# A transformer block on one core: the attended values lie 64 bytes further in SBUF

## The chip, the cores and the metric

The kernel runs on one core of a Trainium2 chip. The metric is the device time of one execution in microseconds. Before the change three runs took 2884.43, 2884.76 and 2886.27 us, with the median at 2884.76.

## What is computed

The input x is 32 sequences of 256 tokens with 256 features, and the context is 32 sequences of 256 tokens with 192 features. All is float32. The block has three parts, each with a layer norm in front and a residual behind it:

```python
h = layernorm(x);  x = attention(h, h,   sa_wq, sa_wk, sa_wv, sa_wo) + sa_bo + x   # 16 heads of 64
h = layernorm(x);  x = attention(h, ctx, ca_wq, ca_wk, ca_wv, ca_wo) + ca_bo + x
h = layernorm(x);  p = h @ ff_w1 + ff_b1                                            # 256 -> 2048
out = (p[..., :1024] * gelu(p[..., 1024:])) @ ff_w2 + ff_b2 + x
```

attention is softmax(q k' / 8) v for each head, and its heads side by side, the *attended values* (1024 features), are multiplied by wo to give 256 features.

## The kernel before

One batch is one sequence. There are 64 attention batches (32 of self attention, then 32 of cross attention), and then 32 batches of the feed-forward. x goes through DRAM between the parts.

Every product of two matrices is made in float32r, with both operands split into a high part and a remainder, and three of the four partial products are added up in PSUM: high x high, high x low, low x high (`three`, line 585, and `product`, line 589, whose matmul is line 591). The first operand of `nc.tensor.matmul(dst, a, b)` is stationary: it is loaded into the array by a LDWEIGHTS instruction ahead of the matmul. The second is moving: it is streamed through. In a trace's row the moving operand stands first: `unit_ps<-w_hi,a_hi` has w_hi moving and a_hi loaded.

An attention batch goes through four steps (`STEP_UNITS`, line 49). In each, TensorE makes the scores of two pairs of heads (`scores`, line 594), then a few *units* through three banks of PSUM, and then the product of probabilities and values for an earlier step (`attend`, line 608). The units are "qk" (queries and keys of a pair of heads: weights loaded, hT moving, 256 columns, 12 matmuls for a head pair's queries and keys together, 11 in cross attention), "v" (values: hT loaded, weights moving, 512 columns, 5 or 6 matmuls), and "wo" (half of the output projection of the batch before: attended values loaded, weights moving, 24 matmuls of 256 columns). In cross attention the second "wo" unit is split: its first 12 matmuls are issued ahead of the two "qk" units of its step and its last 12 behind them (`around` in the loop over the steps).

The attended values are the tiles a_hi and a_lo. In attention ScalarE writes a_hi from PSUM (`attended_hi`, line 855) and VectorE writes a_lo (`attended_lo`, line 1037). In the feed-forward the same two tiles hold the gated hidden layer, written by ScalarE (`hidden_hi`, line 896) and GpSimd (`hidden_lo`, line 1264). TensorE's `project_out` (line 631) and `down` (line 697) load them.

The feed-forward has eight turns for a batch. A turn issues 12 matmuls of `hidden` (line 685: weights loaded, hT moving) and then 6 of `down` (values loaded, weights moving), 18 in all.

Each engine's order is written out by hand, and semaphores connect the engines. The queue of SyncE issues nearly all DMAs.

Tiles in SBUF are allocated one behind another in the order of the `sb(...)` calls, so what stands ahead of a tile sets its address. Ahead of the attended values stand the weights (w_hi and w_lo first of all), constants, the rows of x, hT, queries and keys, the values, the probabilities, and the transposed probabilities `pT`. Behind them stand only `row_blocks` and `rows_in`, through which normalised rows go on their way to DRAM and back transposed. hid and gate are views of the probabilities and take no room.

Of the kernel before, what the change touches and what calls it, by code (L numbers as in the profile page):

```python
# [10 lines left out]
P = 128  # L11
# [150 lines left out]
def block_kernel(nc, x, ctx, ln1_g, ln1_b, ln2_g, ln2_b, ln3_g, ln3_b, sa_wq, sa_wk, sa_wv, sa_wo, sa_bo,  # L162
# [4 lines left out]
    with stack:  # L167
        def sb(name, shape, dt=F32):
            return stack.enter_context(nc.sbuf_tensor(name, shape, dt))
# [55 lines left out]
        blocks = sb("blocks", [P, 2, NB, 2, IT * ROWS * BLK])  # L225
        pT = sb("pT", [P, 2, NB, 2, IT * ROWS * BLK])
        hid = probs[:, 0, 0:2, :]
        a_hi = sb("a_hi", [P, PAIRS, S], F32R)
        a_lo = sb("a_lo", [P, PAIRS, S], F32R)
        gate = probs[:, 1, 0:2, :]  # L230

        row_blocks = sb("row_blocks", [P, DK * NB, IT * BLK])
# [1109 lines left out]
```

## Time and profile before

| | |
|---|---|
| median of 3 runs | 2884.76 us |
| the profiled execution's own time | 2885.64 us |
| its span, first to last instruction | 2883.8 us |
| granted TensorE clock, mean | 0.998 |
| TensorE busy, matmuls | 2861.7 us (99%), 25278 matmuls |
| TensorE busy, weight loads | 2504.0 us (87%) |
| VectorE busy | 2256.4 us (78%) |
| ScalarE busy | 1908.3 us (66%) |
| GpSimd busy | 1470.4 us (51%) |

A row's duration of a matmul reaches from its issue to its modelled end. Matmuls are pipelined, so neighbours overlap, and the time that one more matmul takes is the difference between the starts of two that follow one another. The table by lines gives the duration, and the rows in order of time give the starts.

### The profile page before, as it was taken

What the parts mean: (1) busy time and instruction counts of PE and PEld (TensorE: products, weight loads), DVE (VectorE), ACT (ScalarE), POOL (GpSimd) and SP (SyncE); (2) the same over time, 40 slices, a digit from 0 to 9 for tenths busy, and PEclk for the clock granted to TensorE, in tenths of its full rate; (3) what the DMA queues carried; (4) which work ended last, traced back from release to release, by engine and by line L of the source; (5) the groups of instructions that cost most, each with busy time, mean ns of one, the idle gap of its engine ahead of it and who ended that gap; (6) DMA issues with size and microseconds to landing.
All of it is one profiled execution on the core that took longest, in us unless ns stands there. A gap on an engine that the chain in (4) does not pass through costs nothing.

```text
span 2883.8 us, 72446 instructions
## 1 busy us (share of the span) xinstructions
PE 2861.7 (99%) x25278; PEld 2504.0 (87%) x25278; DVE 2256.4 (78%) x3495; ACT 1908.3 (66%) x6041; POOL 1470.4 (51%) x1310
## 2 busy tenths in 40 slices
PE   8999999999999999999999999999999999999999
PEld 6888888888888888888888888888888889999999
DVE  6888888888888888888888888888888865555554
ACT  6667766677766776777777777777777754444443
POOL 5444444444444444665555555555555554554554
PEclk9999999999999999999999999999999999999999
DMA  5666666666666666677767776666666632222222
GB/s 147 156 161 158 155 155 156 159 152 144 149 149 153 150 148 147 159 166 175 176 170 168 171 168 168 168 161 164 166 165 166 148 99 88 75 73 82 81 73 63
DMA packets 355360, 413.32 MB, mean 143 GB/s; under 512 B 122048, under 2 KB 209472, under 8 KB 355264
## 3 DMA queue, kind: packets, MB, share of 16 engines
q1 hardware_dynamic: 345120, 395.29, 56.9%
q10 hardware_dynamic: 10144, 16.78, 1.6%
q8 instruction: 56, 0.92, 0.1%
q14 instruction: 40, 0.33, 0.0%
HBM read 94.52 MB, written 49.02 MB: 50 GB/s over the span
## 4 chain that ended last, share of the span: by engine, by line
PE 98%; DVE 1%; ACT 1%; POOL 0%; issue 0%; DMA 0%; DVEq 0%; POOLq 0%; ACTq 0%
PE unit_ps L591 55%; PE o_ps L616 16%; PE s_ps L604 14%; PE s_ps L591 12%; DVE neg_max L1019 0%; ACT probs L849 0%; DVE blocks L1033 0%; POOL probs L1251 0%; DMA x_ln<-in_x_dram 0%; ACT qk_hi L880 0%; DVE qk_lo L1044 0%; DVE hT L1014 0%; DVE hT_lo L1057 0%; ACT x_n L826 0%; ACT L826 0%
## 5 line engine op out<-in xcount | busy, mean ns | idle before, releaser
L1251 POOL TENSOR_TENSOR probs<-probs,row_inv 128x1024 f32<-128x1024 f32 x512 | 966.9, 1894 | 911.7 <-DVE row_inv L1024 911.7
L849 ACT ACTIVATE probs<-s_ps,neg_max 128x256 f32<-128x256 f32 x2048 | 948.8, 486 | 404.2 <-DVE neg_max L1019 404.2
L1019 DVE TENSOR_REDUCE neg_max<-s_ps 128x4 f32<-128x1024 f32 x512 | 616.3, 1204 | 71.8 <-PE s_ps L604 71.7
L1033 DVE STREAM_TRANSPOSE blocks<-probs 128x1024 f32<-128x1024 f32 x512 | 632.8, 1236 | 19.8 <-POOL probs L1251 19.8
L591 PE MATMUL unit_ps<-hT_hi,w_hi 128*128 128x256 f32 x2048 | 572.3, 282 | 3.0 <-DVE hT_lo L1057 2.6
L591 PE MATMUL unit_ps<-hT_hi,w_lo 128*128 128x256 f32 x2048 | 555.3, 277 | 0.0
L616 PE MATMUL o_ps<-pT,v_f 128*64 128x256 f32 x4096 | 498.5, 385 | 1.8 <-DVE a_lo L1039 1.8
L591 PE MATMUL unit_ps<-hT_lo,w_hi 128*128 128x256 f32 x1792 | 496.9, 277 | 0.0
L849 ACT ACTIVATION_READ_ACCUMULATOR probs<-s_ps,neg_max 128x1 f32 x2048 | 444.7, 217 | 0.0
L591 PE MATMUL unit_ps<-w_hi,a_hi 128*128 128x256 f32 x1536 | 438.1, 285 | 3.8 <-DVE a_lo L1039 2.8
L591 PE MATMUL unit_ps<-w_hi,a_lo 128*128 128x256 f32 x1536 | 434.9, 283 | 0.0
L591 PE MATMUL unit_ps<-w_lo,a_hi 128*128 128x256 f32 x1536 | 429.7, 280 | 0.0
L616 PEld LDWEIGHTS o_ps<-pT,v_f 128*64 128x64 f32 x4096 | 271.7, 136 | 175.7 <-issue 48.1
L1044 DVE TENSOR_TENSOR qk_lo<-unit_ps,qk_hi 128x512 fp32r<-128x512 f32 x512 | 350.6, 685 | 76.3 <-ACT qk_hi L880 67.9
L591 PEld LDWEIGHTS unit_ps<-hT_hi,w_hi 128*128 128x128 f32 x2048 | 384.9, 188 | 21.2 <-issue 1.5
L591 PEld LDWEIGHTS unit_ps<-hT_hi,w_lo 128*128 128x128 f32 x2048 | 384.9, 188 | 0.0
L591 PEld LDWEIGHTS unit_ps<-hT_lo,w_hi 128*128 128x128 f32 x1792 | 336.8, 188 | 5.7
L1266 POOL TENSOR_TENSOR a_lo<-probs,a_hi 128x256 fp32r<-128x256 f32 x256 | 188.9, 744 | 266.7 <-ACT a_hi L898 264.9
L893 ACT ACTIVATE probs<-s_ps,b_col 128x256 f32<-128x256 f32 x256 | 121.1, 473 | 303.4 <-PE s_ps L591 303.4
L604 PE MATMUL s_ps<-qk_hi 64*128 64x256 f32 x2048 | 315.7, 305 | 6.0 <-DVE qk_lo L1044 6.0
L880 ACT CAST qk_hi<-unit_ps 128x512 fp32r<-128x512 f32 x512 | 313.1, 612 | 8.7 <-PE unit_ps L591 4.7
L1078 DVE SCALAR_TENSOR_TENSOR probs<-s_ps,b_col,probs 128x256 f32<-128x256 f32 x256 | 123.3, 482 | 243.3 <-ACT probs L893 241.2
(73 smaller groups left out, 6011.4 us busy)
## 6 DMA issues: line engine op xcount, KB each, us to landing
pT<-blocks SPq DMA_DIRECT2D x1024, 256.0 KB, 4.6
rows_t_dram<-row_blocks SPq DMA_DIRECT2D x91, 256.0 KB, 4.3
rows_in<-rows_t_dram SPq DMA_DIRECT2D x91, 256.0 KB, 4.1
x_res<-in_x_dram SPq DMA_DIRECT2D x32, 256.0 KB, 4.1
x_sa_dram<-x_out SPq DMA_DIRECT2D x32, 256.0 KB, 4.1
x_ln<-x_sa_dram ACTq DMA_DIRECT2D x32, 256.0 KB, 4.8
ctx_in<-in_ctx_dram SPq DMA_DIRECT2D x32, 256.0 KB, 4.3
x_res<-x_sa_dram SPq DMA_DIRECT2D x32, 256.0 KB, 4.2
```

What stands on the lines that cost most here:

```text
L591: last = nc.tensor.matmul(dst, a, b, start=start and n == 0, stop=stop and n == len(terms) - 1)
L604: last = nc.tensor.matmul(s_ps[:, m % 2, hd, it * S:(it + 1) * S], q[part, r, 0, rows], k[part, r, 1, :], start=n == 0, stop=n == 2)
L616: last = nc.tensor.matmul(o_ps[part, i, :], v_f[:, jt, 2 * (2 * n + i) + hd, :], p[:, jt, hd], start=jt == 0, stop=jt == IT - 1)
L849: op = nc.scalar.activation(probs[:, m % 2, r, :].rearrange("p (j b c) -> p j b c", j=IT, c=BLK), scored.rearrange("p (j c b) -> p j b c", ...
L880: nc.scalar.copy(qk_hi[:, unit[1] % RING, :, :], bank.rearrange("p (a s) -> p a s", a=2)).then_inc(at.qk_hi, 1)
L893: nc.scalar.activation(gate[:, m % 2, :], s_ps[:, m % 4 // 2, m % 2, S:2 * S], ACT.Gelu, bias=b1_col[:, FT + m:FT + m + 1]).then_inc(ff.ga ...
L1019: nc.vector.tensor_reduce(neg_max[:, m % RING, :], s_ps[:, m % 2, :, :].rearrange("p h (i j) -> p (h i) j", j=S), AX_X, ALU.max, negate=Tr ...
L1033: nc.vector.transpose(blocks[:, n % 2, :, m % 2, :].rearrange("p b (j r c) -> p r j b c", j=IT, c=BLK), probs[:, m % 2, :, :].rearrange("p ...
L1044: nc.vector.tensor_tensor(qk_lo[:, m % RING, :, :], unit_ps[:, bank_of(("qk", m)), :].rearrange("p (a s) -> p a s", a=2), f32(qk_hi[:, m % ...
L1078: nc.vector.scalar_tensor_tensor(hid[:, m % 2, :], s_ps[:, m % 4 // 2, m % 2, 0:S], b1_col[:, m:m + 1], gate[:, m % 2, :], ALU.add, ALU.mu ...
L1251: nc.gpsimd.tensor_tensor(probs[:, m % 2, :, :], probs[:, m % 2, :, :], row_inv[:, m % RING, :].unsqueeze(2).broadcast_to([P, ROWS, S]), A ...
L1266: nc.gpsimd.tensor_tensor(a_lo[:, m, :], hid[:, m % 2, :], f32(a_hi[:, m, :]), ALU.subtract).then_inc(ff.u_lo, 1)
```

## The change

Two tiles of 16 floats for each partition (64 bytes) are declared, one ahead of the attended values and one behind them. No instruction reads or writes them, and no instruction is added, removed or moved. a_hi and a_lo lie 64 bytes further, which is at 320 modulo 512 in place of 256. The weights lie at 128 modulo 512, as before. row_blocks and rows_in lie 128 bytes further.

```diff
         pT = sb("pT", [P, 2, NB, 2, IT * ROWS * BLK])
         hid = probs[:, 0, 0:2, :]
+        sb("before_attended", [P, 16])
         a_hi = sb("a_hi", [P, PAIRS, S], F32R)
         a_lo = sb("a_lo", [P, PAIRS, S], F32R)
+        sb("behind_attended", [P, 16])
         gate = probs[:, 1, 0:2, :]
 
         row_blocks = sb("row_blocks", [P, DK * NB, IT * BLK])
```

## Rows read from the trace of the kernel before

**Rows 1.** the page: busy time, share and instructions of each engine; then TensorE's clock by slice.
```profile
PE 2861.7 (99%) x25278; PEld 2504.0 (87%) x25278; DVE 2256.4 (78%) x3495; ACT 1908.3 (66%) x6041; POOL 1470.4 (51%) x1310
...
PEclk9999999999999999999999999999999999999999
```

**Rows 2.** the chain that ended last, its share by engine and line.
```profile
PE unit_ps L591 55%; PE o_ps L616 16%; PE s_ps L604 14%; PE s_ps L591 12%; DVE neg_max L1019 0%; ACT probs L849 0%; DVE blocks L1033 0%; POOL probs L1251 0%; DMA x_ln<-in_x_dram 0%; ACT qk_hi L880 0%; DVE qk_lo L1044 0%; DVE hT L1014 0%; DVE hT_lo L1057 0%; ACT x_n L826 0%; ACT L826 0%
```

**Rows 3.** TensorE's waits: us in total, times, longest.
```profile
PE s_ps L604 <- DVE qk_lo L1044: 6.0, 4, 3.2
```

**Rows 4.** busy us (instructions) of each engine in two stretches, clock, DMA share, GB/s.
```profile
1400.00:2200.00 800.00, 800.00 (x7186) 675.37 (x7185) 696.16 (x1024) 595.79 (x1954) 425.71 (x316) 1.00 0.70 168
2400.00:2800.00 400.00, 400.00 (x3431) 400.00 (x3431) 221.57 (x478) 163.88 (x405) 200.50 (x311) 1.00 0.26 77
```

**Rows 5.** TensorE in order of time: start and duration in us; queries and keys.
```profile
1021.37 0.28 PE L591 MATMUL unit_ps<-hT_hi,w_hi 128*128 128x256 f32 x1
...
1023.29 0.28 PE L591 MATMUL unit_ps<-hT_hi,w_lo 128*128 128x256 f32 x1
1023.41 0.39 PE L591 MATMUL unit_ps<-w_hi,hT_hi 128*128 128x512 f32 x1
```

**Rows 6.** the same, an output projection of self attention.
```profile
1012.63 0.28 PE L591 MATMUL unit_ps<-hT_hi,w_lo 128*128 128x256 f32 x1
1012.74 0.28 PE L591 MATMUL unit_ps<-w_hi,a_hi 128*128 128x256 f32 x1
1012.86 0.27 PE L591 MATMUL unit_ps<-w_lo,a_hi 128*128 128x256 f32 x1
...
1015.46 0.28 PE L591 MATMUL unit_ps<-w_hi,a_lo 128*128 128x256 f32 x1
```

**Rows 7.** the same, one turn of the feed-forward.
```profile
2501.18 0.28 PE L591 MATMUL s_ps<-hT_hi,w_lo 128*128 128x256 f32 x1
2501.29 0.28 PE L591 MATMUL unit_ps<-w_hi,a_hi 128*128 128x256 f32 x1
...
2501.88 0.29 PE L591 MATMUL unit_ps<-w_hi,a_lo 128*128 128x256 f32 x1
2502.01 0.28 PE L591 MATMUL s_ps<-hT_hi,w_hi 128*128 128x256 f32 x1
...
2502.60 0.28 PE L591 MATMUL s_ps<-hT_hi,w_lo 128*128 128x256 f32 x1
...
2503.39 0.28 PE L591 MATMUL unit_ps<-w_hi,a_hi 128*128 128x256 f32 x1
```

**Rows 8.** the same, query units between two halves of an output projection, cross attention.
```profile
1829.71 0.28 PE L591 MATMUL unit_ps<-hT_hi,w_hi 128*128 128x256 f32 x1
...
1832.30 0.28 PE L591 MATMUL unit_ps<-w_hi,a_hi 128*128 128x256 f32 x1
```

**Rows 9.** the same, a unit of values, 512 moving columns.
```profile
1019.51 0.39 PE L591 MATMUL unit_ps<-w_hi,hT_lo 128*128 128x512 f32 x1
...
1020.43 0.39 PE L591 MATMUL unit_ps<-w_lo,hT_hi 128*128 128x512 f32 x1
```

**Rows 10.** the page's DMA issues of the rows between batches: KB each, us to landing.
```profile
rows_t_dram<-row_blocks SPq DMA_DIRECT2D x91, 256.0 KB, 4.3
rows_in<-rows_t_dram SPq DMA_DIRECT2D x91, 256.0 KB, 4.1
```

**Rows 11.** the page's groups of the matmuls that load attended values.
```profile
L591 PE MATMUL unit_ps<-w_hi,a_hi 128*128 128x256 f32 x1536 | 438.1, 285 | 3.8 <-DVE a_lo L1039 2.8
L591 PE MATMUL unit_ps<-w_hi,a_lo 128*128 128x256 f32 x1536 | 434.9, 283 | 0.0
L591 PE MATMUL unit_ps<-w_lo,a_hi 128*128 128x256 f32 x1536 | 429.7, 280 | 0.0
```

## The prediction, made before the changed kernel was run

> **What bounds the kernel now.** The order of reading was: engine totals, chain of waits, TensorE's own waits, then the starts of single matmuls. [...] The chain [rows 2] runs over TensorE's lines alone: L591 (all projections and the feed-forward) has 55% and 12% of it. Its longest total wait for another engine is 6.0 us [rows 3]. In cross attention and in the feed-forward, TensorE is busy for the whole of an 800 us and a 400 us stretch while VectorE, the next fullest, has 696 of 800 and 222 of 400 [rows 4]. So the end is set by how closely matmuls follow one another, and nothing else. A change that neither adds nor removes an instruction can act only through that spacing.
>
> Spacing is not the duration in the rows (0.28 us), which overlaps with the neighbours'; it is the difference of two starts. All matmuls compared here have 256 moving columns and a 128-column load beside them. What they take is:
> - queries and keys, hT moving and weights loaded: 18 starts in 23.41 - 21.37 = 2.04 us, 0.1133 each [rows 5];
> - the output projection, weights moving and attended values loaded: 23 in 15.46 - 12.74 = 2.72 us, 0.1183 each [rows 6];
> - the feed-forward: a turn of 18 (12 of hidden, 6 of down) takes 2503.39 - 2501.29 = 2.10 us, 0.1167 each. In it the last seven before down take 0.79 (0.113), the six of down 0.72 (0.120), and the first five of hidden behind down 2502.60 - 2502.01 = 0.59 (0.118) [rows 7].
>
> The values cost more themselves, and they disturb the matmuls behind them: in the cross-attention batches where a half output projection stands before a query unit, 22 query matmuls, which take 0.1133 elsewhere, take 1832.30 - 1829.71 = 2.59 us, 0.1177 each [rows 8].
>
> **What the address could have to do with it.** [...] From the declared sizes I work out, modulo 512: weights w_hi and w_lo 128; hT_hi, hT_lo, qk_hi, qk_lo 64; a_hi and a_lo 256 (320 after). Slices step by 512 or 1024 bytes, so every matmul of a kind has the same pair. While matmul n streams its moving operand, the load for matmul n+1 reads its stationary one. Take the distance: loaded address less moving address, modulo 512.
> - 64 (hT moves, weights loaded): 0.1133, the clean spacing [rows 5].
> - 128 (weights move, values loaded): 0.1183, and 0.12 at once, from the first matmul behind a clean run [rows 6].
> - 192 (the last hT matmul before the values, with their first load beside it): 1012.74 - 1012.63 = 0.11 and 2501.29 - 2501.18 = 0.11, clean [rows 6, 7].
> - 0 (the last hT matmul before a value unit, hT loaded): 1023.41 - 1023.29 = 0.12, within rounding of clean [rows 5]. The other case of 0, weights moving and weights loaded behind down, took 2502.01 - 2501.88 = 0.13, but in an already disturbed run [rows 7].
> - 448 (weights move, hT loaded, 512 columns): 4 in 1020.43 - 1019.51 = 0.92 us, 0.115 per 256 columns, not clean [rows 9].
>
> After the change the values' runs stand at 192 in place of 128, the load that enters a run from hT at 256 (not seen in the trace), and the one that leaves down stays at 0.
>
> **The parts and their cost.** Two names of 16 floats take no instruction. row_blocks and rows_in, behind the values, move by 128 bytes. VectorE, ScalarE and 182 DMAs touch them, 91 out and 91 in at some 4.3 us each [rows 10]. They carry rows for the next batch, and TensorE's list of waits has nothing that comes of them (its longest entry is [rows 3]), so I take 0. A landing longer by 0.4 us (a tenth) is hidden by that lead; with the cover gone it would be 91 x 0.4 = 36 us, and as TensorE doesn't wait there now, a shorter one gives nothing. ScalarE, VectorE and GpSimd write the values at the new place; no row shows one of their durations depend on a place, and TensorE, which they would have to hold up, waits for them for less than the 6.0 us of its longest entry [rows 3]. I take 0, with that as the bound either way.
>
> The spacing is the whole of the sum. The trace shows distance 192 once per run only, with hT moving. The price for 4608 matmuls of the values (3 x 1536 [rows 11]) is bounded below by the clean 0.1133 and above by the dearest seen at any distance, 0.13. That is far apart (0.1133 to 0.13 against 0.1183: -23 to +54 us); I take the clean end, since it is the one measured at this very distance, at both entries. Then:
> 1. Output projection: 128 units of 24. A run of 23 starts falls from 2.72 to 23 x 0.1133 = 2.61, so 0.113 us x 128 = 14.5 us.
> 2. Feed-forward: 256 turns, about 252 of them regular, fall from 2.10 to 18 x 0.1133 = 2.04, so 0.06 x 252 = 15.1 us. This has the matmuls of hidden that down disturbs.
> 3. Query units between the halves of an output projection, 32 batches: 2.59 - 22 x 0.1133 = 0.097, x 32 = 3.1 us.
> Sum 32.7 us. The profiled execution took 2885.64 us (span 2883.8 and 1.8 around it), so 2852.9. The median of the three runs is 0.9 below it. I say 2853.
>
> What is late next: nothing. The attention part is 2883.8 - 256 x 2.10 = 2346 us, and gains 17.6, 0.75% of it; VectorE, the fullest, would go from 696 of 800 [rows 4] to 696 of 794, 88%.
>
> [...]
>
> **The rivals.**
> - *Partly clean.* The entering load at distance 256, or the one leaving at 0, starts a disturbance that dies out over about five matmuls, as it does in hidden [rows 7]. It costs then what it costs there, 0.02 to 0.03 us in each of 380 runs, or the output projection's runs stay disturbed and only those of the feed-forward are cleared. For: the query run of [rows 8] stays disturbed through all its 22 matmuls although its distance is 64. Against: most runs at 64 do come clean. Half the sum: 2869.
> - *No change.* What is dear is the weights as moving operand, at 128 by itself, whatever is loaded. For: all runs in which weights move are dear (128, 448, the second 0) and all in which hT moves can be clean (0, 64, 192) [rows 5 to 7, 9]; the trace has no counterexample. Against: nothing in the rows says why one multiple of 64 should be dear on its own, and what is read at the same time is the natural partner. 2885. [...]
> - *Slower.* With the weights moving, distance 192 settles into a dearer rhythm than 128. The place is the 4608 matmuls of the values. In the run of [rows 6] single spacings already reach 0.12; were all at 0.122 they would cost 0.0037 x 4608 = 17 us more: 2902. Were they all at the 0.13 of the leaving matmul, 54 us: 2939. It decides from a mean spacing of the values' runs above 0.1183 + 5.8 us / 4608 = 0.1196.
> [...]
>
> **Chances.** Clean 0.40, partly clean 0.20, no change 0.17, slower 0.23. About 0.2% (5.8 us) is what a measurement of this kernel can tell from no change. Faster 0.60, same 0.17, slower 0.23. The range begins just under the clean case, whose own uncertainty is 4 us, and reaches the nearer end of the slower one: 2848 to 2900. The likeliest case's own range is 2848 to 2862.
>
> **What would show it.** Right: in a feed-forward turn, all 18 starts 0.113 apart and the turn at 2.04 us; a run of 23 of the output projection in 2.61 us; the query units behind half a projection at 2.49; busy times of VectorE, ScalarE and GpSimd as before. Wrong in the distance: the turn stays at 2.10 with each start where it was (no change), or the values' own starts lie above 0.12 (slower). Partly: the values at 0.113 but the first five of hidden still 0.118. A difference in the spacing of score or attend matmuls, whose operands don't move, would say that something other than the values' reads was changed.

## The result, and the profile after

| | before | after |
|---|---|---|
| median | 2884.70 us of 4 runs (2884.43 to 2886.27) | 2865.28 us of 4 runs (2864.01 to 2866.57) |
| ratio, 95% interval | | 0.9932 [0.9921, 0.9944] |
| profiled execution, its span | 2885.64, 2883.8 | 2866.01, 2864.2 |

The changed kernel is 19.4 us faster. The forecast was 2853, 32 us faster; the range held the time. The rival "partly clean" (2869) was nearer than the forecast.

The page of the changed kernel, the rows that answer to [rows 1] (line numbers are 2 higher after the diff):
```profile
PE 2842.0 (99%) x25278; PEld 2485.3 (87%) x25278; DVE 2256.3 (79%) x3495; ACT 1912.3 (67%) x6041; POOL 1471.1 (51%) x1310
```
and the longest of TensorE's waits, as in [rows 3]:
```profile
PE s_ps L606 <- DVE qk_lo L1046: 6.0, 4, 3.2
```
TensorE is still the whole of the time (busy for 2842.0 of the 2864.2 us), and its waits are what they were. What changed is the busy time of the three groups of [rows 11], by 4 to 9 us each; no other group of matmuls moved by more than 3:
```profile
L593 PE MATMUL unit_ps<-w_hi,a_hi 128*128 128x256 f32 x1536 | 430.8, 280 | 3.8 <-DVE a_lo L1041 2.8
L593 PE MATMUL unit_ps<-w_hi,a_lo 128*128 128x256 f32 x1536 | 425.7, 277 | 0.0
L593 PE MATMUL unit_ps<-w_lo,a_hi 128*128 128x256 f32 x1536 | 425.7, 277 | 0.0
```
The place is seen in the order of time. An output projection of the changed kernel, to be held against [rows 6] (start, duration; 23 starts from the first row to the last):
```profile
1006.31 0.28 PE L593 MATMUL unit_ps<-w_hi,a_hi 128*128 128x256 f32 x1
...
1008.92 0.28 PE L593 MATMUL unit_ps<-w_hi,a_lo 128*128 128x256 f32 x1
```
It takes 1008.92 - 1006.31 = 2.61 us in place of 2.72: 0.1134 each, as forecast. "Clean" is used, as in the prediction, for a spacing of 0.113 us. Two turns of the feed-forward, against [rows 7]:
```profile
2500.25 0.28 PE L593 MATMUL unit_ps<-w_hi,a_hi 128*128 128x256 f32 x1
...
2500.82 0.28 PE L593 MATMUL unit_ps<-w_hi,a_lo 128*128 128x256 f32 x1
2500.93 0.28 PE L593 MATMUL s_ps<-hT_hi,w_hi 128*128 128x256 f32 x1
2501.05 0.28 PE L593 MATMUL s_ps<-hT_lo,w_hi 128*128 128x256 f32 x1
...
2502.35 0.28 PE L593 MATMUL unit_ps<-w_hi,a_hi 128*128 128x256 f32 x1
...
2503.05 0.28 PE L593 MATMUL s_ps<-hT_hi,w_hi 128*128 128x256 f32 x1
...
2503.41 0.28 PE L593 MATMUL s_ps<-hT_hi,w_hi 128*128 128x256 f32 x1
...
2504.43 0.28 PE L593 MATMUL unit_ps<-w_hi,a_hi 128*128 128x256 f32 x1
```
The reader is to see that the two turns differ. In the first, down's six take 0.68 us (0.113), although the load that entered them stood at distance 256, and the last of them, beside a load at distance 0, is clean too (0.11). But the twelve of hidden behind it take 2502.35 - 2500.93 = 1.42, 0.118 each, from the first to the last. The second turn starts disturbed: 0.70 for down. The same load at distance 0 stands at its end, and this time hidden comes clean behind it: its last nine take 2504.43 - 2503.41 = 1.02, 0.113 each. So one seam, with the same addresses, starts the slow spacing in one turn and ends it in the next, and the turns alternate, 2.10 and 2.08 us, over the whole feed-forward, in place of 2.10 each. The query units between the halves of an output projection, against [rows 8]:
```profile
1886.66 0.28 PE L593 MATMUL unit_ps<-hT_hi,w_hi 128*128 128x256 f32 x1
...
1889.16 0.28 PE L593 MATMUL unit_ps<-w_hi,a_hi 128*128 128x256 f32 x1
```
2.50 us in place of 2.59. The half projection ahead of these, which begins behind the scores, from its second matmul on:
```profile
1885.36 0.28 PE L593 MATMUL unit_ps<-w_lo,a_hi 128*128 128x256 f32 x1
...
1886.66 0.28 PE L593 MATMUL unit_ps<-hT_hi,w_hi 128*128 128x256 f32 x1
```
Its eleven starts take 1.30 us, 0.118 each. These are values' matmuls at distance 192 too, and they are not clean.

Where the 19.6 us of the two spans went, from the starts in both traces: 96 whole output projections went from 2.956 to 2.839 us, up to the start of what follows them, 11.2 us; 32 split ones with their query units from 5.64 to 5.48, 5.1 us; 256 turns from 2.100 to 2.090, 2.6 us. Together 18.9. By kind of matmul, the time from each start to the next adds up over both traces to 19.6 us less for those that load the values (566.6 to 547.0), 2.8 less for queries and keys (691.8 to 689.0) and 3.4 more for hidden (353.9 to 357.3).

### The profile page after: what moved, and what is told of

The parts are those of the page before. It is cut to its first block, busy times and chain, and to the rows that moved or that the text cites. A ratio compares the mean times of both kernels' runs of the same rounds, so it can differ in the third digit from the quotient of the medians.

```text
span 2864.2 us, 72446 instructions
## 1 busy us (share of the span) xinstructions
PE 2842.0 (99%) x25278; PEld 2485.3 (87%) x25278; DVE 2256.3 (79%) x3495; ACT 1912.3 (67%) x6041; POOL 1471.1 (51%) x1310
## 4 chain that ended last, share of the span: by engine, by line
PE 98%; DVE 1%; ACT 1%; POOL 0%; issue 0%; DMA 0%; DVEq 0%; POOLq 0%; ACTq 0%
PE unit_ps L593 54%; PE o_ps L618 17%; PE s_ps L606 14%; PE s_ps L593 12%; DVE neg_max L1021 0%; ACT probs L851 0%; DVE blocks L1035 0%; POOL probs L1253 0%; DMA x_ln<-in_x_dram 0%; ACT qk_hi L882 0%; DVE qk_lo L1046 0%; DVE hT L1016 0%; DVE hT_lo L1059 0%; ACT x_n L828 0%; ACT L828 0%
## 5 line engine op out<-in xcount | busy, mean ns | idle before, releaser
L593 PE MATMUL unit_ps<-w_hi,a_hi 128*128 128x256 f32 x1536 | 430.8, 280 | 3.8 <-DVE a_lo L1041 2.8
L593 PE MATMUL unit_ps<-w_hi,a_lo 128*128 128x256 f32 x1536 | 425.7, 277 | 0.0
```

The costliest lines, as they stand in the source:

```text
L593: last = nc.tensor.matmul(dst, a, b, start=start and n == 0, stop=stop and n == len(terms) - 1)
```

## Experiments

Twelve kernels were run, each in turn with the kernel before. *Distance* is, as in the prediction, the address of what is loaded less the address of what moves. A matmul is paired with the load that runs beside it, which is the one of the matmul that follows. In the kernel before, next to [rows 7], the load of the first a_hi is
```profile
2501.18 0.19 PEld L591 LDWEIGHTS unit_ps<-w_hi,a_hi 128*128 128x128 f32 x1
```
It starts at 2501.18 with the last matmul that moves hT, and its own matmul starts at 2501.29. No row of a trace gives an address: the places are those that the built programs of the kernels give their tiles. The table has all kernels, with the distances modulo 512. "Entry" is the distance of the first load of values, beside the last matmul that moves hT; "leaving down" is that of the first load behind down. "Spacing" is the time of the 23 starts of a whole output projection, divided by 23, and "turn" the turn of the feed-forward, both from the trace and at their medians (for the changed kernel the mean of its two turns).

| kernel | values | q, k, hidden | value units | entry | leaving down | spacing, ns | turn, us | median, us | ratio, 95% |
|---|---|---|---|---|---|---|---|---|---|
| before | 128 | 64 | 448 | 192 | 0 | 118.4 | 2.100 | 2884.7 |  |
| after | 192 | 64 | 448 | 256 | 0 | 113.4 | 2.090 | 2865.3 | 0.9932 [0.9921, 0.9944] |
| all_64 | 128 | 64 | 448 | 192 | 0 | 118.4 | 2.100 | 2884.5 | 0.9999 [0.9989, 1.0009] |
| values_512 | 128 | 64 | 448 | 192 | 0 | 118.4 | 2.100 | 2884.9 | 1.0002 [0.9992, 1.0012] |
| distance_384 | 384 | 64 | 448 | 448 | 0 | 118.4 | 2.100 | 2884.8 | 1.0000 [0.9990, 1.0010] |
| distance_256 | 256 | 64 | 448 | 320 | 0 | 119.2 | 2.080 | 2879.7 | 0.9982 [0.9972, 0.9991] |
| distance_0 | 0 | 64 | 448 | 64 | 0 | 119.2 | 2.080 | 2879.7 | 0.9982 [0.9973, 0.9992] |
| distance_160 | 160 | 64 | 448 | 224 | 0 | 119.6 | 2.100 | 2887.0 | 1.0008 [0.9999, 1.0018] |
| hi_only | 192, 128 | 64 | 448 | 256 | 0 | 116.8 | 2.080 | 2876.1 | 0.9970 [0.9959, 0.9982] |
| h_back | 128 | 128 | 384 | 256 | 0 | 118.4 | 2.140 | 2920.8 | 1.0124 [1.0107, 1.0140] |
| weights_back | 192 | 64 | 0 | 192 | 64 | 113.3 | 2.040 | 2860.9 | 0.9917 [0.9900, 0.9933] |
| uniform_64 | 64 | 64 | 0 | 64 | 64 | 113.3 | 2.040 | 2857.7 | 0.9908 [0.9891, 0.9924] |
| all_192 | 192 | 192 | 320 | 384 | 0 | 117.9 | 2.120 | 2911.6 | 1.0094 [1.0077, 1.0111] |
| moving_192 | 448 | 64 | 384 | 64 | 448 | 117.8 | 2.120 | 2891.1 | 1.0025 [1.0015, 1.0035] |

### Distance or place

The theory is that the distance counts; its rival is that one operand's own place does, the values' or the moving weights'.

**all_64** puts 64 bytes ahead of everything:
```diff
+        sb("before_all", [P, 16])
         w_hi = sb("w_hi", [P, 4, WCOLS], F32R)
```


> 64 bytes are put ahead of the very first tile, so every operand of TensorE lies 64 bytes further and every distance between two of them is as in the kernel before. Theory of distance (what counts is loaded address less moving address, modulo 512): no change, 2884.7 us within 3, feed-forward turn 2.10 us. Rival, place (what counts is where one operand lies by itself: values at 320 good, or weights as moving operand at 128 bad): the values are at 320 here and the weights at 192, so the time moves to 2865 or elsewhere, and the output projection's spacing leaves 0.1183 us.

Measured 2884.5, no change, with the values at 320 as in the changed kernel. A whole output projection of it:
```profile
1011.88 0.28 PE L592 MATMUL unit_ps<-w_hi,a_hi 128*128 128x256 f32 x1
...
1014.60 0.28 PE L592 MATMUL unit_ps<-w_hi,a_lo 128*128 128x256 f32 x1
```
2.72 us, as in [rows 6]. The values lie at 320 modulo 512, where the changed kernel has them, and nothing is gained; so their place by itself is out. That the place of the moving weights by itself is out follows with the changed kernel, which left them where they were and gained.

**h_back** moves hT alone, from 64 to 0:
```diff
+        sb("before_h", [P, 112])
         hT_hi = sb("hT_hi", [P, 2, DK, S], F32R)
         hT_lo = sb("hT_lo", [P, 2, DK, S], F32R)
+        sb("behind_h", [P, 16])
```


> Only hT_hi and hT_lo move, from 64 to 0, so queries, keys and hidden (8960 matmuls) go from distance 64 to 128, the distance the values had before; values and weights stay, the values' own distance stays 128. Theory of distance: these matmuls take 0.1187 in place of 0.1133 us, 8960 x 0.005 = 45 us: 2930 us. Rival, the moving weights at 128 are what is dear: hT moving stays clean wherever it lies, 2885.

Measured 2920.8, 36 us slower. Queries behind a value unit (23 starts):
```profile
1014.13 0.28 PE L593 MATMUL unit_ps<-hT_hi,w_hi 128*128 128x256 f32 x1
...
1016.88 0.29 PE L593 MATMUL unit_ps<-hT_hi,w_lo 128*128 128x256 f32 x1
```
2.75 us, 0.1196 each, where [rows 5] had 0.1133. So distance 128 makes hT as dear as it made the weights. It is 36 us and not the 45 expected, since in the kernel before not all 8960 had been clean (the first of hidden behind down [rows 7] and the query units of [rows 8] were not).

**weights_back** leaves the values where they were and moves the weights instead:
```diff
-        w_hi = sb("w_hi", [P, 4, WCOLS], F32R)
-        w_lo = sb("w_lo", [P, 4, WCOLS], F32R)
+        loaded_hi, loaded_lo = sb("loaded_hi", [P, 2, WCOLS], F32R), sb("loaded_lo", [P, 2, WCOLS], F32R)
+        sb("before_moving", [P, 112])
+        moving_hi, moving_lo = sb("moving_hi", [P, 2, WCOLS], F32R), sb("moving_lo", [P, 2, WCOLS], F32R)
+        sb("behind_moving", [P, 16])
+        w_hi, w_lo = Slots(loaded_hi, moving_hi), Slots(loaded_lo, moving_lo)
```
Slots hands slots 0 and 1 to the first tile and slots 2 and 3 to the second.

> The values stay at 256; the weights that move (slots 2 and 3: values' weights, output projection, second feed-forward matrix) get tiles of their own at 64, while the loaded ones (slots 0 and 1) stay at 128. Distance of the output projection and of down becomes 192 as in the changed kernel, the load that leaves down goes from 0 to 64, the one that enters from hT stays at 192. Theory of distance: output projection clean at 0.1133 us, and as no distance at the ends of down is 0 or 256, all 18 matmuls of a feed-forward turn clean, 2.04 us in every turn: 2852 us. The value units go from 448 to 0, unknown; if they came clean at about 0.11 per 256 columns the time would be 2841. Rival, place of the values: they are at 256 as before, so 2884.7.

Measured 2860.9. An output projection and a turn of it:
```profile
1010.11 0.28 PE L604 MATMUL unit_ps<-moving_hi,a_hi 128*128 128x256 f32 x1
...
1012.72 0.28 PE L604 MATMUL unit_ps<-moving_hi,a_lo 128*128 128x256 f32 x1
```
```profile
2501.31 0.28 PE L604 MATMUL unit_ps<-moving_hi,a_hi 128*128 128x256 f32 x1
...
2503.35 0.28 PE L604 MATMUL unit_ps<-moving_hi,a_hi 128*128 128x256 f32 x1
```
The output projection is clean (2.61 us) with the values at 256, and every turn takes 2.04 us. It missed the 2852 by 9 us. By the starts in both traces, the query units behind a value unit cost 5.3 us more (the reason is told with the next), the value units themselves, now at distance 0, some 2.0 more, and the first halves of the split projections, behind the scores, gained 0.4 in place of 1.8 (they take 1.518 us each, 1.530 before).

**uniform_64** has in addition 96 floats ahead of the values and 32 behind them.

> As weights_back, with the values at 128 in place of 256: every matmul of 256 columns in projections and feed-forward has distance 64, also at the seams. Theory of distance: same as weights_back within 3 us, 2852 (2841), turn 2.04 us in every turn. If distance 64 keeps disturbed runs disturbed, as the query units behind half an output projection showed, those stay and it is 3 us slower than weights_back. Rival, place of the values at 320: 2884.7.

Measured 2857.7, the fastest of all: 0.9908 of the kernel before, and 7.6 us below the changed one. One turn of its feed-forward, then the query units behind a value unit of self attention (23 starts):
```profile
2501.95 0.28 PE L606 MATMUL unit_ps<-moving_hi,a_hi 128*128 128x256 f32 x1
...
2502.63 0.28 PE L606 MATMUL s_ps<-hT_hi,loaded_hi 128*128 128x256 f32 x1
...
2503.99 0.28 PE L606 MATMUL unit_ps<-moving_hi,a_hi 128*128 128x256 f32 x1
```
```profile
1016.38 0.28 PE L606 MATMUL unit_ps<-hT_hi,loaded_hi 128*128 128x256 f32 x1
...
1019.09 0.28 PE L606 MATMUL unit_ps<-hT_hi,loaded_lo 128*128 128x256 f32 x1
```
The turn is 0.68 + 1.36 = 2.04. The queries take 2.71 us, 0.1178 each and never come clean, though their distance is 64; in the kernel before the same run took 2.63 (0.1145, clean after five). What changed ahead of them is the value unit, from distance 448 to 0. For 62 such runs this is 5.0 us. weights_back has it as well.

The 3 us between weights_back and uniform_64 are only in part the layout's. The first half of a split projection, which begins behind the scores, takes 1.478 us here against 1.518: 1.3 us in 32. Of the 96 whole projections 93 take the same 2.812 us in both traces. One, at the change from attention to the feed-forward, takes 4.53 us in weights_back and 2.99 in uniform_64, and there the granted clock differs (the stretch and its length, TensorE's busy time and matmuls, the granted clock, the DMAs' share and GB/s):
```profile
2315.00:2325.00 10.00, 7.19 (x49) 0.83 0.94 235
2315.00:2325.00 10.00, 6.94 (x57) 1.00 0.79 216
```
The first line is weights_back, with a mean granted clock of 0.83 in this stretch; the second is uniform_64, with 1.00. TensorE is idle for 2.81 and 3.06 us of the 10. The mean granted clock is 1.000 in three of the four runs of uniform_64, and 0.998 or 0.999 in those of weights_back. So 1.3 us of the 3 are shown to come from the layout, and the two ratios' intervals overlap.

### One pair at a time

**hi_only**: 16 floats ahead of a_hi and 112 between a_hi and a_lo.

> Only the high part of the values moves 64 bytes (distance 192); the remainder moves 512 and stays at distance 128. Two loads of three are at 192. Theory of distance, pair by pair: in a run the matmul beside a load of a_lo takes about 0.12 us and perturbs the next, so the output projection lies between 0.1133 and 0.1183, the gain in attention is about half, and the total is 2870 to 2882. Rival: one operand out of place keeps the whole run disturbed, no gain, 2885.

Measured 2876.1, within the expectation. An output projection, 23 starts:
```profile
1009.88 0.28 PE L593 MATMUL unit_ps<-w_hi,a_hi 128*128 128x256 f32 x1
...
1012.56 0.27 PE L593 MATMUL unit_ps<-w_hi,a_lo 128*128 128x256 f32 x1
```
It takes 2.68 us, between 2.61 and 2.72, and the turns take 2.08. In the trace the second half of a projection repeats 116, 113 and 118 ns, and the 116 is the matmul beside the load of a_lo. That is a period of three, as the loads have it, and two of the three are above 113: so a load at distance 128 counts by itself, and its cost does not fall on the matmul beside it alone.

### The map of distances

The first of these, **values_512**, has 128 floats ahead of the values, the others 32, 64, 96 and 8 with what makes 128 behind them. From here on some expectations give a spacing as a count of cycles of 1.2 GHz. It is a unit of time, 1/1.2 ns: 138, 142 and 144 are 115.0, 118.3 and 120.0 ns. The traces have spacings of 115 ns (the first of an output projection in the changed kernel), of 118 (hidden behind down, there) and of 120 (between pairs of score matmuls in the kernel before, the commonest there).

> The kernel before with 512 bytes ahead of the values. If only the distance modulo 512 counts: 2884.7 us within 3. If the period is longer, or nearness in memory counts, another time.

> Values at 384, distance 256 to the moving weights and 320 at the entry from hT. No theory of the map yet: if odd multiples of 64 are clean and even ones dear, as 64, 192 against 128, then 2885 or more. If 128 is the one dear place, 2865.

> Values at 0, distance 384 to the moving weights, 448 at the entry from hT. If a distance counts by its parity in units of 64: even, so a rhythm of 142 to 144 cycles of 1.2 GHz as at 128 and 256, and 2880 to 2885 us. If every distance has its own rhythm: anything from 2865 to 2900.

> Values at 128 like the weights, distance 0, and 64 at the entry. By parity: even, 142 to 144 cycles, 2880 to 2885 us. The score matmuls run at distance 0 with a steady 144, which says 144 as well: 4608 x 1.3 ns = 6 us above before at most.

> Values at 288, 32 bytes further than before and 32 short of the changed kernel. If what counts is which line of 64 bytes an operand starts in, this is as before (2885) or as the changed kernel (2865). If it counts in smaller steps, the values' spacing is between or beyond the two; a start off a multiple of 64 may also cost something by itself, to be seen in the first matmul of a run.

values_512 gave 2884.9 as expected. An output projection at distance 384:
```profile
1011.65 0.28 PE L593 MATMUL unit_ps<-w_hi,a_hi 128*128 128x256 f32 x1
...
1014.38 0.28 PE L593 MATMUL unit_ps<-w_hi,a_lo 128*128 128x256 f32 x1
```
2.73 us, 2.723 by the starts in nanoseconds, which is what distance 128 takes; and each of its 23 spacings is that of the kernel before within a nanosecond. distance_0 and distance_256 agree with each other in the same way (2.741 both). So for these even multiples of 64 the period is 256 and not 512. The even multiples of 64 are dear (118.4 ns at 128 and 384, 119.2 at 0 and 256) and have two rhythms. An output projection in distance_256:
```profile
1012.61 0.28 PE L593 MATMUL unit_ps<-w_hi,a_hi 128*128 128x256 f32 x1
...
1014.63 0.28 PE L593 MATMUL unit_ps<-w_hi,a_lo 128*128 128x256 f32 x1
...
1015.35 0.28 PE L593 MATMUL unit_ps<-w_hi,a_lo 128*128 128x256 f32 x1
```
From 1014.63 on it is 0.12 for each, to the nanosecond 120, while distance 128 repeats 120, 119, 115, 118, 122. Yet distances 0 and 256 cost less in the feed-forward (2.08 a turn) than 128 does. Of the 0.019 us, 0.012 are gained in down itself (0.707 against 0.720; its last matmul takes 121 ns and not 128), and the rest in hidden (1.375 against 1.381). Distance 160, off the multiples of 64, is no better than 128: a run repeats spacings of 116 to 125 ns.

### Can a clean rhythm be had by distance alone?

**all_192** puts hT 128 bytes back as well (96 floats ahead of it, 32 behind), and 16 floats on each side of the values:

> Values at 320 as in the changed kernel, and hT at 448, so that queries, keys and hidden stand at distance 192 too; the value units go to 320, and the entry from hT to the values to 384. In the changed kernel the load that leaves down (distance 0) is followed by a matmul of 142 cycles of 1.2 GHz and a disturbed turn at distance 64, while the same late load at distance 192 (first matmul of the values) is followed by 138 and then clean ones. If distance 192 recovers where 64 doesn't, every feed-forward turn takes 2.04 us: 2852 us, if the value units cost what they did. If the disturbed rhythm is met at 192 as well, 2865 or more.

The expectation failed: 2911.6. Queries behind a value unit (23 starts):
```profile
1009.96 0.28 PE L595 MATMUL unit_ps<-hT_hi,w_hi 128*128 128x256 f32 x1
...
1012.67 0.28 PE L595 MATMUL unit_ps<-hT_hi,w_lo 128*128 128x256 f32 x1
```
2.71 us, 0.1178 each, though at distance 192. The output projection takes 117.9 ns as well. Values and weights lie where they lie in the changed kernel, where it was clean: of all that these matmuls read, nothing has moved, only hT, which is read ahead of them. So the distance of the pair doesn't settle the spacing alone.

**moving_192** is uniform_64 with 16 floats ahead of the moving weights and 112 behind them:

> The weights that move get a tile of their own at 192 (not at 64 as in uniform_64), and the values lie at 128. Modulo 256, the period that the map of distances shows, output projection and down stand at 192, the load that leaves down at 192, the entry at 64: all odd multiples of 64, so the feed-forward is clean, 2.04 us a turn, and the output projection too. What differs from uniform_64 is the value units, 128 in place of 0. If they leave the query units behind them clean, those 32 runs gain 0.08 us each and the time is 2855; if 128 leaves them disturbed as 0 does, 2858; if 128 costs the value units themselves more, 2860.

This failed too: 2891.1. Eight of its ten runs lie between 2889.0 and 2892.3, and two, the profiled one among them, at 2902.2 and 2900.5. So the trace shows an execution that is 11 us longer than the median, and the spacings of the other eight were not seen. One turn of it:
```profile
2501.58 0.28 PE L606 MATMUL unit_ps<-moving_hi,a_hi 128*128 128x256 f32 x1
...
2503.70 0.28 PE L606 MATMUL unit_ps<-moving_hi,a_hi 128*128 128x256 f32 x1
```
2.12 us, 0.1178 each on average, although all distances in a turn are odd multiples of 64 (only the value units, in attention, stand at 384). So at 64 and at 192 there are two steady rhythms, one of 113.3 ns and one of 117.8 (spacings of 117 and 118, now and then 119), and the place of the two operands doesn't say which of them a run has. The traces point at what stands ahead of the run: in the changed kernel the values are clean behind queries and slow behind scores. A run can keep the slow rhythm over turns, as here.

## Why the prediction was right in its sign and short in its size

1. *The bound is TensorE's spacing and nothing else*: right. Its waits (the longest 6.0 us in both) and the other engines' busy times (VectorE 2256.4 and 2256.3 us, ScalarE 1908.3 and 1912.3) stayed, and the experiments moved the time with the spacing.
2. *What counts is the distance between what is loaded and what moves*: right, shown by all_64 (both moved, no change), weights_back (the other one moved, same gain in the projection) and h_back (another pair of operands, at 128, a like loss). The rival "no change", the moving weights' own place, is out. But the distance isn't the whole of it, and here the forecast had luck. It took a whole run at distance 192 for clean from a single matmul per run, which moved hT. In the changed kernel that held for 93 of the 96 whole projections and not for the 32 first halves behind the scores (0.118), and in all_192 it held for none, with values and weights at the same places.
3. *Term 1, the output projection*, 14.5 us for 128 units: 13.6 measured. Each whole unit gave 0.116 us against 0.113; a split one gave 0.075 (0.010 in its first half, 0.065 in its second), 2.4 us for 32 against 3.6.
4. *Term 2, the feed-forward, 15.1 us*: this is the term that was mis-sized. It measured 2.6. The prediction had two rows for the load that leaves down, at distance 0: 0.12 and 0.13, neither of them plainly clean. Its sum put nothing for it. In the changed kernel the matmul beside that load is clean (0.11), but the one after it is late (0.12), and in every other turn all twelve of hidden stay slow and hand it on to the next down. Down gained 0.024 us a turn of the 0.04 that it had to give, and hidden lost 0.013 in place of gaining 0.02. With the leaving load at 64 (weights_back, uniform_64) all turns take 2.04, which is what term 2 had said. Those two also changed the entry, from 256 to 192 and to 64; the trace speaks for the leaving load, since down behind the entry at 256 is clean when hidden before it was (0.68 us), and no run changed one of the two alone.
5. *Term 3, the query units, 3.1 us*: 2.590 became 2.505 for 32, 2.7 us; right.
6. *row_blocks and rows_in, the writers of the values: 0*: nothing of them is seen in the waits.
7. *The rival "partly clean"* named the leaving load and was nearest in time, in part by luck. It had the disturbance die out over five matmuls, and by its own price (0.02 to 0.03 us in each of 380 runs) the time would be 2861 to 2864, not the 2869 that it gives. Its other form, a feed-forward cleared and a projection not, is the reverse of what was measured.

With term 2 as measured the sum is 32.7 - 15.1 + 2.6 = 20.2, against 19.4 between the medians.

The runs show mean spacings of 113.3 to 119.6 ns for one shape, with a granted clock of 0.998 to 1.000 over each whole run, by where the loaded and the moving operand lie to each other. So for these float32r matmuls the time does depend on the pair that is read at once. What in the hardware makes it so, no run shows.

What stays open: why an odd multiple of 64 has two rhythms, and what in the way a run is entered picks one. Within a trace it repeats: in the kernel before, 93 of the 96 whole output projections have the same 23 spacings within a nanosecond, so it isn't noise. From one execution to the next it may not: the two groups of times of moving_192 would fit that, and it was not looked into. The value units at 448 and the leaving load at 64 were not had together. Both move the same tile, and the leaving load's distance is the sum of that of the queries and that of the value units (64 + 448, which is 0 modulo 512), so not all three can be odd multiples of 64 while the value units and down move one tile.

## What to carry to other kernels

Where TensorE is never idle and each matmul has a load beside it, look at the spacing of starts by kind of matmul, not at busy time; a difference of 4% between kinds of one shape (0.1133 and 0.1183 us) came from addresses here. Try padding tiles so that what is loaded lies an odd multiple of 64 bytes, modulo 256, from what moves beside it, and count the matmuls at the seams between kinds as pairs of their own. Then time it: of the five layouts here with the values at 64 or 192 modulo 256, three were faster than the kernel before and two slower.

## What the runs showed of the hardware

- The spacing of 256-column float32r matmuls with a 128-column load, in runs with a mean granted clock of 0.998 to 1.000, was 113.3 or 117.8 ns at distances 64 and 192 (and 117.8 at 448, in moving_192), and in the part of an output projection that repeats 118.7 on average at 128 and 384 (the kernel before, distance_384) and 120 at 0 and 256 (distance_0, distance_256). Moving all operands by 64 bytes changed nothing (0.9999), nor did moving the values by 512 (1.0002).
- What stands ahead of a run can set its spacing for all of it: 12 matmuls of hidden in the changed kernel, 24 query matmuls in uniform_64, both 0.118 at distance 64.
- 64 bytes of padding were worth 0.7% of a kernel of 72446 instructions, and the best layout 0.9%; the worst tried cost 1.2%.
